# Earlier stores, a turn in two halves, a buffer of its own, and sums with the data stationary: one change in four places of a macaron block

### Which function is being tuned?

```
x = x + 0.5 * ffn(layernorm(x))
x = x + attn(layernorm(x))
x = x + 0.5 * ffn(layernorm(x))

ffn: top 3 of 12 experts by softmax(x @ Wr.T + br); each expert
     relu(x @ w1[e] + b1[e]) @ w2[e] + b2[e], hidden size 640,
     times one weight w_e per expert, added for the rows that chose it
     pooled = out.mean(axis=1)          # per batch, over 512 rows
     phi = sigmoid(relu(pooled @ Wp1 + bp1) @ Wp2 + bp2)
     out * (1 - 0.8 * (phi > 0.7))
```

### Which lines change?

Four places are changed.

1. `STORE_BEFORE` is (6, 7, 8, 9) in place of (7, 9, 11): the four stores of split rows of call 0 stand ahead of the loads of experts 6, 7, 8 and 9 in SP's order, where one stood ahead of each of 7, 9 and 11 and the fourth behind all.
2. The two units of block 0 have a DMA transpose each. The first unit's gather and turn have their own semaphores, SP turns it as soon as it is gathered, and TensorE waits for the second unit's turn only ahead of its second unit. The counts of `gathered[0]` change, and GpSimd waits for both turns before it gathers block 2.
3. The last block's result has its own place YT, in the half of XG[1] that the last block does not use, so that VectorE does not wait for block 27's scatters.
4. The batch sums are computed with the data stationary and the one-hot columns moving: for each batch of a chunk two matmuls of 128x128 against 128x4, into two banks, which gives the sums already turned. The transposes, one scaling over 4 x 256 and a copy become one scaling over 128 x 8. The gate is computed without reciprocal: 1 + e < 1/0.7 in place of 1 / (1 + e) > 0.7.

```diff
-        GATHERS = (NB // 2 * W, NB // 2 * W - 1)
+        GATHERS = (NB // 2 * W - 1, NB // 2 * W - 1)
...
-        STORE_BEFORE = (7, 9, 11)
+        STORE_BEFORE = (6, 7, 8, 9)
...
                 q = b % 2
-                sp.wait_ge(gathered[q], 16 * GATHERS[q] * f + 16 * (W * ((b - q) // 2) + units(b)))
                 sp.wait_ge(layer1, f * NB + b + 1)
-                sp.dma_start_transpose(XT[q][:, 0:4 * units(b), :],
-                                       XG[q][:, 0:units(b) * 2 * D]).then_inc(turned[q], 16)
+                first = 0
+                if b == 0:
+                    sp.wait_ge(gathered_unit0, 16 * (f + 1))
+                    sp.dma_start_transpose(XT[0][:, 0:4, :], XG[0][:, 0:2 * D]).then_inc(turned_unit0, 16)
+                    first = 1
+                sp.wait_ge(gathered[q], 16 * GATHERS[q] * f + 16 * (W * ((b - q) // 2) + units(b) - (1 - q)))
+                sp.dma_start_transpose(XT[q][:, 4 * first:4 * units(b), :],
+                                       XG[q][:, first * 2 * D:units(b) * 2 * D]).then_inc(turned[q], 16)
...
                     pool.wait_ge(turned[q], 8 * (f * NB + b - q))
+                    if b == 2:
+                        pool.wait_ge(turned_unit0, 16 * (f + 1))
...
-                    ).then_inc(gathered[q], 16)
+                    ).then_inc(gathered_unit0 if b == 0 and u == 0 else gathered[q], 16)
...
+                rows = YO[q]
                 if b == LAST:
+                    rows = YT
...
-                    pe.wait_ge(turned[q], tcount(f, b, q))
                     pe.wait_ge(relu_done, f * NB + b + 1)
+                    if isinstance(b, int) and b == 0:
+                        pe.wait_ge(turned_unit0, 16 * (f + 1))
+                    else:
+                        pe.wait_ge(turned[q], tcount(f, b, q))
                     for u in range(W):
                         if u:
+                            if isinstance(b, int) and b == 0:
+                                pe.wait_ge(turned[0], tcount(f, 0, 0))
                             tiles = first_weights(es[u])
...
-                        ins = matmul(bank[1][0:B, 0:D], of_batch[:, b, :], O[:, c * B + b, :],
-                                     c == 0 and b == 0, c == NC - 1 and b == B - 1)
+                        for k in range(KC):
+                            ins = matmul(bank[1 + k][:, 0:B], O[:, c * B + b, k * P:(k + 1) * P], of_batch[:, b, :],
+                                         c == 0 and b == 0, c == NC - 1 and b == B - 1)
                 ins.then_inc(pool_psum, 1)
-                pe.wait_ge(pool_turned, 2 * f + 1)
-                for k in range(KC):
-                    ins = nc.tensor.transpose(bank[4][:, k * B:(k + 1) * B], pooled_rows[:, k * P:(k + 1) * P],
-                                              ident[0:B, 0:B])
-                ins.then_inc(pool_turned, 1)
...
-                    dve.wait_ge(y_sent[1], sent(f, LAST, 1))
                     dve.wait_ge(tail_second, f + 1)
-                    v.scalar_tensor_tensor(YO[1][:, 0:D], result(1)[:, 0:D], wsc[:, bass.ds(e, 1)],
+                    v.scalar_tensor_tensor(YT, result(1)[:, 0:D], wsc[:, bass.ds(e, 1)],
...
-                v.tensor_scalar(pooled_rows[:, :], bank[1][0:B, 0:D], 1.0 / N, None, ALU.mult).then_inc(pool_turned, 1)
-                dve.wait_ge(pool_turned, 2 * f + 2)
-                v.tensor_copy(pooled[:, :], bank[4][:, 0:KC * B]).then_inc(pool_ready, 1)
+                v.tensor_scalar(pooled[:, :].rearrange("p (k b) -> p k b", k=KC), PS[:, 1:1 + KC, 0:B], 1.0 / N, None,
+                                ALU.mult).then_inc(pool_ready, 1)
 
                 dve.wait_ge(phi_exp, f + 1)
-                step(v.tensor_scalar(gate[:, :], gate[:, :], 1.0, None, ALU.add))
-                step.settle()
-                step(v.reciprocal(gate[:, :], gate[:, :]))
-                step.settle()
-                step(v.tensor_scalar(gate[:, :], gate[:, :], 0.7, None, ALU.is_gt))
+                step(v.tensor_scalar(gate[:, :], gate[:, :], 1.0, 1.0 / 0.7, ALU.add, ALU.is_lt))
                 step.settle()
```

More of the change, by code:

```diff
@@ L200, in build @@
         YO = [carve(W * D) for _ in range(2)]
+        YT = XG[1].bitcast(F32)[:, D:2 * D]
         XT.append(carve(W * 2 * D, F16).rearrange("p (m r) -> p m r", r=P))
@@ L221, in build @@
         assert pooled_at + D <= xn_at
-        pooled_rows = A[0:B, pooled_at:pooled_at + D]
         rest_at = [0, chunk, 2 * chunk, xn_at + T * D]
@@ L348, in build @@
         turned = [sem(f"turned{q}") for q in range(2)]
+        gathered_unit0 = sem("gathered_unit0")
+        turned_unit0 = sem("turned_unit0")
         layer1 = sem("layer1")
@@ L358, in build @@
         ones_ready = sem("ones_ready")
-        pool_turned = sem("pool_turned")
         tail_first = sem("tail_first")
@@ L564, in scatter @@
                         bass.IndirectOffsetOnAxis(ap=place[:, at:at + 1], axis=0),
-                        YO[q][:, u * D:(u + 1) * D], None).then_inc(y_sent[q], 16)
+                        rows[:, u * D:(u + 1) * D], None).then_inc(y_sent[q], 16)
             LAG = 4
@@ L828, in combine @@
                 act.wait_ge(hid_psum, f + 1)
-                nc.scalar.activation(phid[:, :], bank[2][:, 0:B], ACT.Relu, bias=bp1_s[:, :]).then_inc(hid_ready, 1)
+                nc.scalar.activation(phid[:, :], bank[4][:, 0:B], ACT.Relu, bias=bp1_s[:, :]).then_inc(hid_ready, 1)
                 act.wait_ge(phi_psum, f + 1)
@@ L1030, in combine @@
                     for b in range(B):
-                        ins = matmul(bank[1][0:B, 0:D], of_batch[:, b, :], O[:, c * B + b, :],
-                                     c == 0 and b == 0, c == NC - 1 and b == B - 1)
+                        for k in range(KC):
+                            ins = matmul(bank[1 + k][:, 0:B], O[:, c * B + b, k * P:(k + 1) * P], of_batch[:, b, :],
+                                         c == 0 and b == 0, c == NC - 1 and b == B - 1)
                 ins.then_inc(pool_psum, 1)
-                pe.wait_ge(pool_turned, 2 * f + 1)
-                for k in range(KC):
-                    ins = nc.tensor.transpose(bank[4][:, k * B:(k + 1) * B], pooled_rows[:, k * P:(k + 1) * P],
-                                              ident[0:B, 0:B])
-                ins.then_inc(pool_turned, 1)
                 pe.wait_ge(pool_ready, f + 1)
                 for k in range(KC):
-                    ins = matmul(bank[2][:, 0:B], Wp1_s[:, k, :], pooled[:, k * B:(k + 1) * B], k == 0, k == KC - 1)
+                    ins = matmul(bank[4][:, 0:B], Wp1_s[:, k, :], pooled[:, k * B:(k + 1) * B], k == 0, k == KC - 1)
                 ins.then_inc(hid_psum, 1)
```

### What does the profiler show before the change?

One profiled execution on the slowest core, in us unless ns is written; L12 is line 12 of the kernel. 1 busy time (PEld: TensorE's weight loads), 2 busy tenths in 40 slices (PEclk: granted clock), 3 DMA queues, 4 the chain that ended last, 5 costly groups with the idle time before them and its releaser, 6 DMA issues.

```text
span 775.6 us, 20410 instructions
## 1 busy us (share of the span) xinstructions
PE 616.6 (79%) x7344; PEld 532.3 (69%) x7345; DVE 461.6 (60%) x986; ACT 303.8 (39%) x892; POOL 322.4 (42%) x282
## 2 busy tenths in 40 slices
PE   1403566999999999649999997436999999999952
PEld 1302566999999998217888886326999999999711
DVE  6946898444444444257889887981444444444434
ACT  2918988244433334012323232434443334444200
POOL 1501335467777763101010100413677777776300
PEclk9999988899999999878999998558999999999995
DMA  9990623355444441740000000307544444444193
GB/s 300 372 381 29 174 66 76 96 145 140 115 115 115 122 116 49 249 140 12 1 0 0 0 2 1 109 14 181 111 114 116 117 119 118 122 115 105 52 319 114
DMA packets 109158, 90.01 MB, mean 116 GB/s; under 512 B 68544, under 2 KB 97728, under 8 KB 108736
## 3 DMA queue, kind: packets, MB, share of 16 engines
q1 hardware_dynamic: 97792, 58.58, 27.4%
q0 software_dynamic: 11328, 30.95, 13.0%
HBM read 52.27 MB, written 21.76 MB: 95 GB/s over the span
## 4 chain that ended last, share of the span: by engine, by line
PE 56%; DVE 15%; issue 9%; SPq 6%; ACT 6%; DMA 5%; DVEq 1%; POOL 1%; ACTq 0%; POOLq 0%
PE PS L847 55%; SPq L522 3%; DMA A<-expert_rows 2%; ACT A L754 2%; DVE W L1245 2%; SPq L463 1%; DVE A L1599 1%; ACT A L632 1%; DMA expert_rows<-A,place 1%; DMA X<-x 1%; DVE A L1298 1%; ACT A L735 1%; DVE A L1466 1%; DVE A L1308 1%; DVE A L1464 1%
## 5 line engine op out<-in xcount | busy, mean ns | idle before, releaser
L847 PE MATMUL PS<-A,W 128*128 128x128 f16 (+1 forms) x3796 | 250.5, 228 | 27.7 <-DVE W L1245 17.6
L847 PEld LDWEIGHTS PS<-A,W 128*128 (+1 forms) x3796 | 241.4, 107 | 36.0 <-DVE W L1245 19.1
L754 ACT ACTIVATE A<-PS,b1s 128x128 f32<-128x128 f32 x600 | 161.0, 389 | 226.8 <-PE PS L847 226.8
L847 PE MATMUL PS<-W,A 128*128 (+1 forms) x1898 | 237.1, 281 | 2.9 <-DVE A L1466 2.2
L547 POOL DMA_INDIRECT A<-xn_rows,token x118 | 167.0, 1416 | 123.6 <-DVE token L1425 64.9
L847 PEld LDWEIGHTS PS<-W,A 128*128 128x128 f16 (+1 forms) x1898 | 191.2, 104 | 28.6 <-issue 2.0
L1464 DVE CAST A<-A 128x1280 f16<-128x1280 f32 x58 | 48.2, 832 | 205.2 <-ACT A L754 186.9
L562 POOL DMA_INDIRECT expert_rows<-A,place x118 | 119.1, 1010 | 110.1 <-DVE A L1474 83.5
L847 PE MATMUL PS<-A 32*128 32x128 f32 (+3 forms) x1248 | 71.7, 286 | 35.4 <-ACT A L735 31.8
L847 PEld LDWEIGHTS PS<-A 32*128 32x128 f32 (+3 forms) x1248 | 57.3, 151 | 47.4 <-DVE A L1392 28.7
L1466 DVE TENSOR_TENSOR A<-A 128x1280 f16<-128x1280 f32 x58 | 86.6, 1492 | 2.0
(11 more groups left out here) (165 smaller groups left out, 405.6 us busy)
## 6 DMA issues: line engine op xcount, KB each, us to landing
W<-w SPq DMA_DIRECT2D x24, 640.0 KB, 10.6
A<-expert_rows SPq DMA_DIRECT2D x24, 512.0 KB, 8.8
xn_rows<-A SPq DMA_DIRECT2D x8, 512.0 KB, 7.1
A<-b SPq DMA_DIRECT2D x2, 1536.0 KB, 8.4
X<-x SPq DMA_DIRECT2D x4, 512.0 KB, 5.9
out<-X SPq DMA_DIRECT2D x8, 256.0 KB, 3.0
A<-xn_rows,token POOLq DMA_INDIRECT x118
expert_rows<-A,place POOLq DMA_INDIRECT x118
```

What stands on the lines that cost most here:

```text
L754: return nc.scalar.activation(into[q][:, (c * W + u) * P:(c * W + u + 1) * P], hidden(q, c)[:, u * P:(u + 1) * P], ACT.Relu, bias=b1s[:, b ...
L847: return nc.tensor.matmul(out_, l, r, start=start, stop=stop_, skip_group_check=True)
```

### What were the times without the change?

| | us |
|---|---|
| median of the runs | 777.78 |
| the profiled execution | 777.38 |
| its span | 775.6 |
| TensorE matmuls busy | 616.6 (79%) |
| VectorE busy | 461.6 (60%) |
| ScalarE busy | 303.8 (39%) |
| GpSimd busy | 322.4 (42%) |

### What happened to the run time?

The kernel now needs 1.6% less time.

The changed kernel takes 764.83 us in the median of four runs (763.96 to 766.57), the kernel before beside it 777.01: a ratio of 0.9844, 95% interval 0.9817 to 0.9872, so 12.2 us less, and faster beyond the 0.3% that was set. 765.8 was forecast.

The account below looks back on a forecast made before the run. TensorE carried 56% of the chain, but savings lay in hand-overs, the largest VectorE's 11.87 us wait in routing. Terms -10.1 - 0.9 - 1.1 + 1.3 - 0.8 = -11.6 took 777.38 to 765.8 us; range 762 to 770.

Parts of the forecast that it names:

- Stores: Routing, call 0: the fourth store lands about 50.7, so VectorE's first mark starts near 50.8, not 60.92; -10.1 us, bounds 11.8 and 0.
- Rival 3: Routing, call 0: stores land with the whole queue, so moving them changes nothing at VectorE; 775.9 us, chance 0.05.
- Turn in halves: Block 0: nothing in call 0; in call 1 layer 2 of block 1 starts at 544.1, not 545.00; -0.9 us, bounds -2.5 and +0.7.
- it is not passed on: Call 1: layer 1 of block 0 ends 1.5 to 2.5 us sooner, but b2's load at 536.32 holds block 1's relu and split.
- my cap: Call 1: layer 2 of block 1 could start no sooner than 544.1, with the first gather at 519.18.
- a gap between the units: Call 1, layer 1 of block 0: TensorE would show a gap between its first and second unit; no size given.
- Own buffer: End of call 0's blocks: the last scatter starts at 311.87, not 312.95; -1.1 us, and 0 in call 1.
- rival 2: A pause without cause moves, such as GpSimd's 3.33 us at 303.43: one more gives 769, that one gone 764.4; chance 0.12.
- Stationary sums and gate: Pooling: sums +1.3 us (call 0 +1.6, call 1 -0.3) at 1.2 GHz; gate -0.8 us, 0.4 in either call.
- the nearest row in kind: Routing of call 1: TensorE busy 4.00 of 4.00 us with small products at clock 0.50, so 1.2 GHz taken for both poolings.
- Rival 1: Pooling keeps its 2.4 GHz in call 0: 2.2 us less, 763.6; in both calls about 762; chance 0.22.
- Rival 4: Pooling: each new row costs a lone fp32 row's 0.58 us, +21.8 and +20.7 in the two calls, 806 us; chance 0.03.

### Why was the prediction right, and where it was not?

*Stores*: -10.1 forecast, -10.71 in the trace, -10.85 alone, -10.55 in the repeat. The mechanism is shown by three places in the queue: 3.44 and 1.02 us for one expert. The term was mis-sized by 0.6, because SP came to the fourth store at 39.97 and not at about 41, and it landed 10.2 later as ever; of the 1.8 us of wait that should stay, 1.1 did. Rival 3 (landing with the whole queue) fell: moved by one expert the landing moved by one expert's loads.

*Turn in halves*: -0.9 forecast; the profiled pair shows +1.3 over call 1's blocks, the mean of seven traces -1.1, with a spread that leaves even the sign open. If the size was met, it was by accident. The step "it is not passed on" named a real limit, b2's load, but took its time as fixed at 536.32. b2's weighting started 17.14 behind the first gather before, 16.04 in the changed kernel and 15.49 in the run with the stores one expert back; there the clock stayed up, layer 2 of block 1 started 22.99 behind the gather where my cap said 24.9, and the gain was passed on. Where the clock falls, as in the changed kernel, the step fails: block 1's split was done 23.50 behind the gather, and TensorE came to layer 2 at 26.21 only, by its own queue. That clock I had not put into this part at all. Its first layer 1 came nearly as worked out: the half turn landed in 3.19 us (4.27 in the repeat) and TensorE started 6.14 behind the gather (6.3 to 7.3 forecast). The sign that I named, a gap between the units, did not show.

*Own buffer*: -1.1 forecast, 1.08 shown. The further 0.75 of the changed kernel goes with the halves, as the run with the buffer and without the halves shows. This is rival 2, a pause that moves, and it came in part: the pause was not gone, which I had priced at 1.4, but stood one scatter later, ahead of block 27's second. In call 1, which I had left out, it is new and costs 0.5, so that both together are worth 0.2 us.

*Stationary sums and gate*: +1.3 - 0.8 = +0.5 forecast. The trace gives +1.09 in call 0 and -0.78 in call 1, together +0.3. Here the choice of the clock was the whole question, and the nearest row in kind decided it rightly: 0.50, 3.58 us for sixteen rows (3.7 forecast). Rival 1 fell in every one of the traces with the new sums; with idle matmuls between them the clock fell too. By the rule of the Trainium skill ("TensorE: Matmul & The Clock Gate", What's actually happening), that the clock follows how busy TensorE has been, a pooling as busy as the old one should have kept its 2.4 GHz. The traces do not agree, if busy is what the profile shows as busy: TensorE was busy for 3.40 of 3.40 us at 0.50 in the changed kernel's last chunk, and with idle matmuls for 4.00 of 4.00 us while the clock fell. Rival 4 fell: a row takes 0.22 us at the lower clock.

*The range.* 762 to 770 held the measured 764.83. The repeat of the same program gave 761.08, just outside. The range had a term for a pause but none for how much one program varies, and that is larger (756.95 to 767.12) than all small terms together. So that the sum of small terms came out within 1 us is luck in part; what is shown is the stores, 10.7 of the 12.2 us. The 0.3% that I took as what can be told apart is too fine for a single median here.

*What is open.* The loads of the results took 22.67 us from the first issue to the last sum in call 0 before and 21.66 after; in the other programs it is 21.65 to 22.66 whatever the change, so the 1.0 of the table is no effect of the change. Why the clock falls in one execution and not in another, and what GpSimd's pause is, wasn't tried.

### What carries over to other kernels?

Where one engine issues a long line of loads, look for the transfer that somebody waits for and count the bytes ahead of it: here moving four stores gave 10.7 of 12 us, each expert of 1280 KB passed was 3.4, and the gain ended exactly where the waiting engine's own work ended. Replacing wide products by many with few columns saves steps on paper, but price it at the lower clock. And before a term of 1 us is believed, run one program several times: what two traces differ in may be the clock alone.

### What did the runs show of the hardware?

- One and the same program ran between 756.95 and 767.12 us; in its two traces the way from the first gather of call 1 to its last scatter was 215.72 and 213.19 us, with and without a stretch at 1.2 GHz in layer 2 of block 0. That the clock makes most of the 10 us is not shown.
- The granted clock fell from 1.00 to 0.50 inside a stretch in which TensorE was busy for 4.00 of 4.00 us, with f32 products of 512 and of 4 columns (idle matmuls in the pooling, call 0).
- Sixteen f32 rows with a 128x128 load and 4 columns take 3.58 us at 1.2 GHz and 1.84 at 2.4.
- A DMA transpose of one unit of block 0 in call 1 landed 2.91, 3.19 and 4.27 us after its issue in three executions, one of two units 3.58 and 4.53 in two others: half the size is not half the time, and the spread is as large as the gain.
- A pause of 1.7 to 2.6 us on GpSimd stood ahead of block 27's first scatter in six programs (call 0 alone) and ahead of its second scatter in eight traces of six others (both calls). The two kinds differ in GpSimd's program by one wait and its counts, far ahead of it. The profile puts the first down to issue and the second down to an engine that the scatter does not wait for.
